# A layer loop on TensorE written out over eight turns, and small copies moved from VectorE to ScalarE

## The diff under test

TensorE runs the first eight turns written out, then a loop of five passes (one for each other layer) with eight turns in each. `shift_in` and `shift_x1` are made on ScalarE with the same regions. The norm's last step, the addition of the bias, becomes `move_normed` on ScalarE, an activation with a bias. One semaphore, `ff_dve`, is split into three, with waits to match. The first copy `shift_in(0, 0)` ahead of the loop moves too.

```diff
@@ TensorE
             pe.wait_ge(consts, 16 * NCONST)
             pe.wait_ge(cleared, 5)
-            for it in range(AHEAD + 2):
+            for it in range(NT):
                 body(it)
-            with pe.Fori((AHEAD + 2) // 2, TURNS // 2) as two:
-                body(two * 2)
-                body(two * 2 + 1)
+            with pe.Fori(1, DEPTH) as l:
+                for i in range(NT):
+                    body(l * NT + i)
             for it in range(TURNS, TURNS + AHEAD):
                 body(it)
@@ ScalarE
+            def shift_in(it, b):
+                i = it % NT
+                for lower in range(2):
+                    r = slice(64 * lower, 64 * lower + 64)
+                    col = b * ROW + PAD - lower + i * TILE
+                    nc.scalar.copy(xin[r, b, :], xt[r, bass.ds(col, TILE)]).then_inc(xin_ready, 1)
+
+            def shift_x1(t):
+                wait_taken(act, t, ("wo0", None))
+                wait_taken(act, t, ("wo1", None))
+                for lower in range(2):
+                    r = slice(64 * lower, 64 * lower + 64)
+                    nc.scalar.copy(xf[r], x1[r, :, 1 - lower:1 - lower + TILE]).then_inc(xf_shifted, 1)
+
+            def move_normed(t):
+                act.wait_ge(xn_scaled, t + 1)
+                nc.scalar.activation(xn[:], xsq[:], ACT.Identity, bias=par[:, LB:LB + 1]).then_inc(xn_ready, 1)
@@ ScalarE's body
+                    if s == 1 and has_turn(it, 0):
+                        shift_in(it, 1)
                     if s == 3 and has_turn(it, 1):
                         square_deviation(it - 1)
                     if has(it, s - 2):
                         take_turned(it, s - 2)
+                    if s == 3 and has_turn(it, 0) and not (isinstance(it, int) and it + 1 == TURNS):
+                        shift_in(it + 1, 0)
...
                     if has(it, s):
                         floor_k(it, s)
+                    if s == 2 and has_turn(it, 1):
+                        shift_x1(it - 1)
                     if s == 3 and has_turn(it, 1):
                         invert_deviation(it - 1)
                     if has(it, s - 2):
                         take_out(it, s - 2)
+                    if s == 3 and has_turn(it, 1):
+                        move_normed(it - 1)
@@ VectorE
                 nc.vector.scalar_tensor_tensor(out=xsq[:], in0=xf[:].rearrange("p b t -> p (b t)"), scalar=par[:, LG:LG + 1],
-                                               in1=rstd[:], op0=ALU.mult, op1=ALU.mult).then_inc(ff_dve, 1)
-                dve.wait_ge(ff_dve, t * 4 + 3)
-                nc.vector.tensor_scalar(xn[:], xsq[:], par[:, LB:LB + 1], None, ALU.add).then_inc(ff_dve, 1)
+                                               in1=rstd[:], op0=ALU.mult, op1=ALU.mult).then_inc(xn_scaled, 1)
@@ VectorE's body
-                    if s == 1 and has_turn(it, 0):
-                        shift_in(it, 1)
...
                         attention_sum(it - 1, 1)
-                        shift_x1(it - 1)
...
-                    if s == 3 and has_turn(it, 0) and not (isinstance(it, int) and it + 1 == TURNS):
-                        shift_in(it + 1, 0)
```

More of the change, by code:

```diff
@@ L738, in phase_layers @@
         x1_step = sem("x1_step")
-        ff_dve = sem("ff_dve")
+        xf_shifted = sem("xf_shifted")
+        xn_scaled = sem("xn_scaled")
+        xn_ready = sem("xn_ready")
         ff_act = sem("ff_act")
@@ L981, in average @@
                 if name == "mean":
-                    pe.wait_ge(ff_dve, t * 4 + 2)
+                    pe.wait_ge(xf_shifted, t * 2 + 2)
                 else:
@@ L991, in hidden @@
                 if c == 0:
-                    pe.wait_ge(ff_dve, t * 4 + 4)
+                    pe.wait_ge(xn_ready, t + 1)
                 m = P if c < 2 else FFR
@@ L1186, in _ @@
             nc.scalar.preload_act_table_set(LN_EXP)
+            shift_in(0, 0)
             for it in range(AHEAD + 1):
@@ L1261, in _ @@
         def _(dve):
[L1262 to L1269, removed]
             def set_flag(it):
@@ L1360, in attention_sum @@
                                         ALU.add).then_inc(free[bank_of(job)], 1)
[L1362 to L1367, removed]
             def take_mean(t):
                 job = ("mean", None)
-                dve.wait_ge(ff_dve, t * 4 + 2)
+                dve.wait_ge(xf_shifted, t * 2 + 2)
                 wait_full(dve, t, job)
@@ L1454, in _ @@
             dve.wait_ge(cleared, 5)
-            shift_in(0, 0)
             for it in range(AHEAD + 1):
```

## The program it belongs to

```python
x = L0_attn_hidden_states
xn = _layernorm(x, axis=-1)
s = _L0_attn_ref(xn, ...)             # state-space branch
g = _silu(_L0_ffn_ref(xn, ...))       # six layers, below
return x + s * g

def shift_tokens(t):                  # lower 64 channels now, upper 64 from one token before
    a, s = jnp.split(t, 2, -1)
    s = jnp.pad(s, ((0, 0), (1, 0), (0, 0)))[:, :-1]
    return jnp.concatenate([a, s], -1)

def attn_layer(x, Wqkv, qs, ksc, Wo): # 16 heads of 64, window 32
    q, k, v = heads(x @ Wqkv)
    q, k = rotary(l2norm(q) * qs), rotary(l2norm(k) * ksc)
    return local_attention(q, k, v) @ Wo    # each window sees itself and the one before

def ffn_layer(x, g, bln, W1, b1, W2, b2):
    mu = x.mean(-1, keepdims=True)
    var = ((x - mu) ** 2).mean(-1, keepdims=True)
    xn = (x - mu) / jnp.sqrt(var + 1e-05) * g + bln
    a, gate = jnp.split(xn @ W1 + b1, 2, -1)
    return a * jax.nn.gelu(gate, approximate=False) @ W2 + b2

for i in range(6):
    x = attn_layer(shift_tokens(x), ...) + x
    x = ffn_layer(shift_tokens(x), ...) + x
```

## Where the time went without the edit

| | before |
|---|---|
| time, median of three | 4422.34 us (4421.08 to 4442.18) |
| profiled execution, own time | 4414.02 us |
| its span | 4412.2 us |
| mean granted TensorE clock | 0.937 |
| TensorE matmul busy | 3758.5 us (85%) |
| VectorE busy | 3458.9 us (78%) |
| ScalarE busy | 2555.3 us (58%) |
| GpSimd busy | 2227.9 us (50%) |

### Profiler output for the unedited kernel

The page is one execution under the profiler, slowest core; times in us unless marked ns, Lnnn a source line. Parts: engine busy times, 40 slices in busy tenths (PEclk is TensorE's granted clock), DMA queues, the critical chain, the costliest instruction groups (busy, mean ns, idle before and its releaser), DMA issues. The chain is left out here.

```text
span 4412.2 us, 128749 instructions
## 1 busy us (share of the span) xinstructions
PE 3758.5 (85%) x50656; PEld 2377.7 (54%) x50848; DVE 3458.9 (78%) x4380; ACT 2555.3 (58%) x3985; POOL 2227.9 (50%) x2155
## 2 busy tenths in 40 slices
PE   3777777768989999999899999989899989999896
PEld 1222222246666666666666666656566666666664
DVE  5999999957777877777787778777777778777774
ACT  2444444336666666666666666666666666666663
POOL 1444344445555555555555555555555555555552
PEclk7777777789999999999999999999999999999998
DMA  1000000044444444444444444444444444444443
GB/s 34 3 3 3 3 3 3 3 110 104 108 98 103 122 110 106 96 101 110 111 102 100 101 115 116 102 104 97 118 106 101 96 101 105 118 104 101 105 99 91
DMA packets 122713, 376.62 MB, mean 85 GB/s; under 512 B 35272, under 2 KB 41040, under 8 KB 112816
## 3 DMA queue, kind: packets, MB, share of 16 engines
q1 hardware_dynamic: 122224, 368.87, 34.2%
HBM read 50.11 MB, written 4.19 MB: 12 GB/s over the span
## 5 line engine op out<-in xcount | busy, mean ns | idle before, releaser
L1228 POOL TENSOR_TENSOR pr<-pr,qinv 128x512 f32<-128x512 f32 x384 | 422.5, 1121 | 1355.3 <-DVE pr L1335 1355.3
L889 PE MATMUL ring<-xin,wqk 128*128 128x256 f32 x3072 | 742.6, 388 | 89.0 <-issue 52.1
L889 PEld LDWEIGHTS ring<-xin,wqk 128*128 128x128 f32 x3072 | 579.4, 192 | 314.5 <-issue 152.6
L1070 ACT ACTIVATE sqs<-ring 128x512 f32<-128x512 f32 x768 | 441.9, 594 | 277.8 <-PE ring L889 275.7
L303 PE MATMUL ps_y<-hc,m_ident 128*128 128x512 f32 x512 | 389.7, 904 | 231.2 <-DVE hc L534 231.2
L1116 ACT COPY prt<-ps_p 64x1024 f32<-64x1024 f32 x384 | 386.7, 1007 | 320.9 <-PE ps_p L949 318.7
L1297 DVE SCALAR_TENSOR_TENSOR sines<-ring,parq,tabs 128x512 f32<-128x512 f32 x768 | 569.4, 741 | 0.0
L1342 DVE TENSOR_REDUCE ssum<-pr 128x16 f32<-128x1024 f32 x192 | 234.0, 1219 | 389.6 <-ACT pr L1099 388.1
L1218 POOL TENSOR_TENSOR qr<-qr,moved 128x512 f32<-128x512 f32 x384 | 497.7, 1317 | 4.6 <-DMA moved<-sines 4.6
L1218 POOL TENSOR_TENSOR kr<-kr,moved 128x512 f32<-128x512 f32 x384 | 483.1, 1279 | 3.1 <-DMA moved<-sines 3.1
L447 POOL TENSOR_TENSOR dBu<-dtx,bsp 128x1024 f32<-128x1024 f32 x128 | 326.6, 2552 | 288.5 <-ACT bsp L388 164.8
(11 more groups left out here) (130 smaller groups left out, 6374.1 us busy)
## 6 DMA issues: line engine op xcount, KB each, us to landing
moved<-sines SPq DMA_DIRECT2D x1536, 128.0 KB, 2.3
vals<-vals SPq DMA_DIRECT2D x96, 768.0 KB
tabs<-in_tables SPq DMA_DIRECT2D x49, 512.0 KB, 3.5
vals<-vals SPq DMA_DIRECT2D x96, 128.0 KB
vals<-vhalo SPq DMA_DIRECT2D x96, 128.0 KB
vhalo<-vals SPq DMA_DIRECT2D x95, 128.0 KB, 2.9
wqk<-in_wqk SPq DMA_DIRECT2D x12, 512.0 KB, 4.5
wv<-in_wv SPq DMA_DIRECT2D x6, 512.0 KB, 5.4
```

The source lines that it names most:

```text
L889: last = nc.tensor.matmul(ps_of(job)[:, TILE * c:TILE * (c + 1)], wqk[:, kq, 4 * o + 2 * g + c, :], xin[:, b, :], start=True, stop=True)
L1070: nc.scalar.activation(sqs[:, kq, 2 * g:2 * g + 2, :], ps_of(job), ACT.Square).then_inc(squared, 1)
L1228: nc.gpsimd.tensor_tensor(v, v, factor.unsqueeze(2).broadcast_to([P, NWIN, 2 * WIN]), ALU.mult).then_inc(q_scaled, 1)
```

## Measured

Change in run time: -1.4%.

The changed kernel takes 4368.59 us, the median of four executions (4363.14 to 4372.06), against 4425.15 us of the kernel before beside it: 57 us less, a ratio of 0.9864 with a 95% interval of 0.9836 to 0.9892.

The account below looks back on a forecast made before the run. The prediction took TensorE to pace the layer stage: 42 us from back edges and 55 from the turned norms' wait sum to 97 us (4325 us), cut to about 70 for other waits, giving 4350 us, between 4305 and 4405.

Parts of the forecast that it names:

- the two waits: TensorE's waits at its loop's back edges and for the turned norms in the second value projection; together 97 us.
- TensorE paces the stage: Layer stage: a turn takes about 70 us, TensorE idles briefly and seldom, while VectorE, ScalarE and GpSimd wait on one another.
- The input copies and the token shift: On VectorE: moving them counts nothing, since it waits there anyway for ScalarE's exponentials and behind the shift for the mean.
- The back edges: TensorE's loop, first matmul of a pass: five of 22 edges are left, so 17 x 2.47 = 42 us go.
- The wait for the turned norms: TensorE's second value projection: the bias addition ahead on VectorE leaves, 1.15 us in each of 48 turns, 55 us.
- What would come back: TensorE, coming sooner, meets other waits (the rotation's banks, the turned copy), so about 70 of 97 us is taken.
- The copy of the turned probabilities: On ScalarE: idles 1.6 us for TensorE each time, so input copies fit ahead; also named among waits TensorE may meet.
- The other side: ScalarE's additions ahead of exponentials and turned copy delay the softmax chain 2.5 us a turn, 120 us: 4445 us; slower 0.06.
- ScalarE's new work: Seven operations more a turn on ScalarE, an estimated 0.3 to 0.6 us each, some 3.5 us.

## Review

### Why the prediction was right: the two waits went, and more of their sum was lost than it allowed for

**The main cause.** The kernel became 57 us faster (4425.15 to 4368.59 us) since TensorE, which paces the layer stage, lost most of two of its waits: the loop's back edges (52.1 to 15.1 us) and the second value projection's wait for the turned norms, which on VectorE stood behind the bias addition (53.3 to 10.4 us). Each was tried by itself. The loop written out, alone: 20 us, ratio 0.9959 (0.9942 to 0.9976). The bias addition on ScalarE, alone: 43.5 us, ratio 0.9899 (0.9872 to 0.9925). Both and nothing else: ratio 0.9871 (0.9835 to 0.9907), against 0.9864 for the whole change. So the bias addition carried about two thirds.

**TensorE paces the stage.** Right. VectorE was relieved of 296 us of work. The input copies and the token shift were 223 us of VectorE's time before (121.4 and 101.6), and moving them changed nothing that can be measured: the prediction counted nothing for them, since VectorE waits there anyway. In the whole change VectorE waited longer for ScalarE's exponentials instead (388 us before, 533 after).

**The back edges, forecast at 42 us.** The prediction counted 17 edges of 2.47 us. The waits at the edges fell by 37 us, and by 41 with the loop alone, so the count held. In time they were worth half: with the loop alone 20 us. Some of the rest came back as waits for VectorE, 16 us with the loop alone. The stops that nothing in the profile explains also moved: with the loop alone TensorE stood 49.9 us in the midst of the score matmuls where it had stood 29.8, in single stops of up to 4.7 us, and 21.5 us less at the output projection and ahead of the turning of the probabilities. With no loop at all the stops in the score matmuls were fewer and not gone (40.3 us), and the time was lower by about another 20 us (ratio 0.9819, 0.9784 to 0.9853). What they wait for was not shown. Supply of instructions is a guess that would fit, since the stops fall in the stretch with the most instructions in the least time (128 matmuls in about 1.6 us). The Trainium skill, "Runtime: NRT & Kernel Launch", section "Instruction fetch mechanics", says that a taken branch whose target is outside the current window of two pages breaks the sequential prefetch and stalls until the target is fetched: the 2.3 to 2.9 us at every back edge of the kernel before are in line with it, but no run shows that they are fetches. It also has crossing from one block of instructions to the next as mostly hidden; the stops of 3 to 4 us in a stage without any jump do not bear that out, if they are fetches.

**The wait for the turned norms, forecast at 55 us.** The prediction took the wait to be the bias addition ahead of it, 1.15 us in each of 48 turns. Right in mechanism and nearly in size: with the bias addition alone moved, it fell from 53.3 to 2.9 us and the time by 43.5.

**What would come back.** The prediction took 27 of its 97 us off, and named TensorE's waits for the rotation to free a bank and ScalarE's copy of the turned probabilities. The first came: 33 us more of waiting for the rotation. TensorE coming sooner makes a part of it: with the loop alone, and nothing moved to ScalarE, it rose from 21.7 to 30.2 us. With the bias addition alone it was 38.1, with loop and bias, and all copies still on VectorE, 50.3, with the whole change 55.0, so the copies add little; whether the bias addition on ScalarE has a share of its own was not separated. The copy of the turned probabilities did not come: ScalarE still waited 251 us for TensorE there, from 1500 to 4300 us. The stops in the score matmuls were not foreseen: 26 us more, of which 17 were made up for by fewer stops at the output projection and ahead of the turning of the probabilities. The forecast gain was 72 us (4422 to 4350), the measured one 57. The mis-sized term is the discount: of the 97 us the two waits gave 80, and with what came back 40 us were lost and not 27.

**The other side, 4445 us.** The prediction's rival had ScalarE's new work, in order ahead of the exponentials, hold up the softmax chain by 2.5 us a turn and make the kernel slower. The work was 3.55 us a turn, as forecast (3.5), and the kernel was faster: it did not hold up TensorE by that much. A trace of it can be seen: with one pair of input copies taken off ScalarE again the wait for the turned norms was 3.3 us instead of 10.4. The time with that pair back on VectorE, ratio 0.9847 (0.9821 to 0.9873), was some 15 us below the change's; the two intervals overlap, so this is not shown beyond the noise.

### What to carry to other kernels

Look for the pacing engine's own short waits, and for the single operation that stands right ahead of what ends each; here moving that one (1.15 us) off the producer's stream was worth 43.5 us, and moving four times its work from places where the producer waits anyway nothing that could be measured. A loop's back edge is read in a trace as a wait with no releaser at the first instruction of each pass; count the edges, but do not price them in full (here 41 us of edges were worth 20), since the pacing engine meets other waits sooner and longer straight code can have stops of its own. Try the parts of such a change alone: here one of the three moved operations carried the moves.

### What the hardware showed beyond that

The same copies took very different times on VectorE, and this went with what GpSimd did. In the kernel before, start and us of the fourth unit's copies, of the operations of GpSimd around them, and of a later second unit's:

```profile
2534.67 2.58 POOL L1228 TENSOR_TENSOR pr<-pr,qinv 128x512 f32<-128x512 f32 x2 [6.62 <-DVE pr L1335]
...
2535.20 1.15 DVE L1384 TENSOR_SCALAR xn<-xsq,par 128x512 f32<-128x512 f32 x1
...
2536.85 1.83 DVE L1269 COPY xin<-xt 64x256 f32 x2
2537.21 2.60 POOL L1218 TENSOR_TENSOR qr<-qr,moved 128x512 f32<-128x512 f32 x2
...
2563.56 1.06 POOL L1236 TENSOR_TENSOR pr<-pr,sinv 128x512 f32<-128x512 f32 x1
...
2567.82 0.60 DVE L1269 COPY xin<-xt 64x256 f32 x2
```

The pair took 1.83 us beside GpSimd's work and 0.60 us when GpSimd had been idle since 2564.62. In the whole profile the 98 copies beside which GpSimd was idle took 272 to 293 ns each, and the 96 beside its work 545 to 1261 ns. The bias addition, whose 1.15 us made the wait, took 1146 to 1152 ns in the 47 executions beside GpSimd's work and 486 ns in the one without. On ScalarE it took 721 to 723 ns in all 48, 47 of them beside GpSimd's work. So a part of what its move gained is probably that ScalarE's time does not depend on GpSimd. The slow and the fast copies also stand in different units, so the place could matter too. The Trainium skill, "SBUF — State Buffer", section "Who interferes with whom", calls the port pair that VectorE and GpSimd share an exclusive lock and the only place where engines contend for SBUF; the durations agree with it, but no run here changed GpSimd's work to test it.
